# Four cross-attention layers on one Trainium2 core: side operations of the 64-wide attention spread over its steps, output projection two batches later, and fewer constant products in the last layer

## The edit

Three things are changed.

1. In `wide_attention` VectorE's side operations move so that most steps hold one: the small softmax to at 0, the reciprocal in two halves (the second half at 2), `scale_values` to at 3, 5, 6 and 7, the two halves of `normalise` to at 2 and 4, its bias to at 6, `measure` to at 4. `lower_values` goes from VectorE to GpSimd, one step after each `scale_values` (at 4, 6, 7 and 0), together with ScalarE's `upper_values`.
2. The output projection OP of a batch is issued two batches later instead of one, at 2, ahead of that step's other bank products, and VectorE takes it in the same step. The loop has three more steps.
3. In L3x the constant product is left out in every step that follows a step with a bank product. L0x keeps all of its own.

```
-        return range(-8, LAST_PAIR + 8)
+        return range(-8, LAST_PAIR + 11)
...
-        if at == 7 and 0 <= b - 1 < B:
-            out.append(("OP", b - 1))
+        if at == 2 and 0 <= b - 2 < B:
+            out.insert(0, ("OP", b - 2))
...
+SCALE_AT, UPPER_AT = (3, 5, 6, 7), (4, 6, 7, 0)
...
+            def lower_values(b, i):          # now in the GpSimd program
+                pool.wait_ge(u_hi_ready, 4 * b + i + 1)
+                at = b % 2 * PAIRS + 2 * i
+                pool.tensor_tensor(u_lo[:, 2 * i:2 * i + 2, :], u_sb[:, at:at + 2, :], u_hi[:, 2 * i:2 * i + 2, :],
+                                   ALU.subtract).then_inc(u_lo_ready, 1)
...
                 if 0 <= n < LAST_PAIR:
                     add_up(2 * n + 1)
+                if at in UPPER_AT and 0 <= b - 1 - (at == 0) < B:
+                    lower_values(b - 1 - (at == 0), UPPER_AT.index(at))
...
-                if at >= 4 and 1 <= b <= B:
-                    upper_values(b - 1, at - 4)
+                if at in UPPER_AT and 0 <= b - 1 - (at == 0) < B:
+                    upper_values(b - 1 - (at == 0), UPPER_AT.index(at))
...
                 for key in sh.uses(n - 1) if n > -8 else ():
-                    if key[0] != "MT" and key[0] != "R":
+                    if key[0] not in ("MT", "R", "OP"):
                         take(key)
-                if at >= 4 and 1 <= b <= B:
-                    lower_values(b - 1, at - 4)
+                if at == 2 and 1 <= b <= B:
+                    invert(b - 1, 1)
                 if 0 <= r < LAST_PAIR:
                     row_max(r, 1)
                 for key in sh.uses(n):
-                    if key[0] == "MT" or key[0] == "R":
+                    if key[0] in ("MT", "R", "OP"):
                         take(key)
-                if at == 6 and 1 <= b + 2 < B:
-                    normalise(b + 2)
-                if ipa and at == 6 and 0 <= b < B:
-                    small_softmax(b)
-                if at == 0 and 2 <= b <= B:
-                    measure(b - 2)
-                if at == 1 and 1 <= b <= B:
-                    invert(b - 1)
-                if 3 <= at < 7 and 1 <= b < B:
-                    scale_values(b - 1, at - 3)
-            take(("OP", B - 1))
+                if ipa and at == 0 and 0 <= b - 1 < B:
+                    small_softmax(b - 1)
+                if at == 1 and 1 <= b <= B:
+                    invert(b - 1, 0)
+                if at in SCALE_AT and 1 <= b < B:
+                    scale_values(b - 1, SCALE_AT.index(at))
+                if at in (2, 4) and 1 <= b + 2 < B:
+                    normalise(b + 2, at // 2 - 1)
+                if at == 4 and 0 <= b - 2 < B - 1:
+                    measure(b - 2)
+                if at == 6 and 1 <= b + 2 < B:
+                    add_bias(b + 2)
             measure(B - 1)
...
+    def filled(self, n):                     # class Narrow
+        return self.fill_always or not self.bank_uses(n - 1)
...
-                keep_busy(n + LEAD, sh.lead_fill if n < HG else sh.step_fill if n < STEPS else 0)
+                keep_busy(n + LEAD, sh.lead_fill if n < HG else sh.step_fill if n < STEPS and sh.filled(n) else 0)
```

More of the change, by code:

```diff
@@ L86, with __init__ @@
 class Narrow:
[L89 removed]
+    def __init__(self, name, clip, bias, mask, out_bias, gate, opening_fill, lead_fill, step_fill, fill_always):
+        self.fill_always = fill_always
         self.opening_fill, self.lead_fill, self.step_fill = opening_fill, lead_fill, step_fill
@@ L718, in _ @@
                     break
-                sp.wait_ge(r_step, b + 1)
+                sp.wait_ge(r_step, 2 * (b + 1))
                 if b:
@@ L861, in _ @@
                     if p >= 2 * PAIRS:
-                        full(act, ("OP", p // PAIRS - 2))
+                        act.wait_ge(u_lo_ready, 4 * (p // PAIRS - 2) + p % PAIRS // 2 + 1)
                     act.copy(u_sb[:, p % (2 * PAIRS), :], u_ps[:, 0, :]).then_inc(u_ready, 1)
@@ L1078, in small_softmax, with normalise, add_bias @@
                                   ALU.mult).then_inc(ipa_step, 1)
-            def normalise(b):
-                if b:
+            def normalise(b, t):
+                if b and t == 0:
                     full(dve, ("XT", b - 1))
[L1083 to L1087, removed]
+                at = b * QT + t
+                ins = dve.tensor_scalar(xn[:, t, :], x_res[:, at, :], mv[:, at, 0:1], rstd[:, at:at + 1],
+                                        ALU.subtract, ALU.mult)
+                if t == QT - 1:
+                    ins.then_inc(xn_ready, 1)
+            def add_bias(b):
                 x = x_res[:, b * QT:(b + 1) * QT, :]
@@ L1108, in measure, with invert @@
                     dve.bn_aggr(after[1][:, t, :], after[0][:, t, :])
[L1110 to L1115, removed]
-                if b < B - 1:
+            def invert(b, half):
+                cols = slice(half * P, (half + 1) * P)
+                if half == 0:
+                    dve.wait_ge(sums_taken, b + 1)
+                    if b:
+                        dve.wait_ge(r_written, 64 * b)
+                dve.reciprocal(r_sum[:, cols], sums[:, cols]).then_inc(r_step, 1)
+                if half == 0 or b < B - 1:
                     return
-                dve.wait_ge(r_step, b + 1)
+                dve.wait_ge(r_step, 2 * B)
                 dve.tensor_scalar(r_hi[:, :], r_sum[:, :], R_SCALE, None, ALU.mult).then_inc(r_ready, 1)
@@ L1151, in _ @@
             dve.wait_ge(rstd_ready, 2)
-            normalise(0)
+            for t in range(QT):
+                normalise(0, t)
+            add_bias(0)
             for n in sh.steps():
```

11 lines of the change are left out of this document (3 added, 8 removed).

## The computation

```
x = x + tanh(g_xattn[0]) * _L0_xattn_ref(_layernorm(x), ctx, ...)   # heads 8 wide
x = x + tanh(g_ffn[0])   * _L0_ffn_ref(_layernorm(x), ...)
x = x + tanh(g_xattn[1]) * _L1_xattn_ref(_layernorm(x), ctx, ...)   # heads 64 wide, 4 extra context tokens
...
x = x + tanh(g_xattn[2]) * _L2_xattn_ref(_layernorm(x), ctx, ...)   # heads 64 wide
...
x = x + tanh(g_xattn[3]) * _L3_xattn_ref(_layernorm(x), ctx, mask, ...)   # heads 8 wide, masked
...
# the 64-wide attention (layers 1 and 2):
q, k, v = split(hidden @ Wq), split(ctx @ Wk), split(ctx @ Wv)
probs = softmax(einsum('bhsd,bhkd->bhsk', q, k) * scale)
out = einsum('bhsk,bhkd->bhsd', probs, v).reshape(B, S, 1024) @ Wo + bo
```

## The kernel as it stood

| | us |
|---|---|
| median of 3 runs | 2021.28 (2016.14, 2021.28, 2021.36) |
| profiled execution, its own time | 2020.53 |
| its span in the profile | 2018.7 |
| TensorE busy | 1759.0 (87%) |
| VectorE busy | 1358.9 (67%) |
| ScalarE busy | 1013.5 (50%) |
| GpSimd busy | 1004.1 (50%) |

### Profiler output for the unedited kernel

How to read it: one execution, slowest core, us unless ns; L and a number is a source line. 1 busy time by engine, 2 the same in 40 slices (tenths; PEclk the granted TensorE clock), 3 DMA queues, 4 the chain that set the end, 5 groups by cost and what they waited for, 6 DMA issues and landing times. The chain is left out here.

```text
span 2018.7 us, 42215 instructions
## 1 busy us (share of the span) xinstructions
PE 1759.0 (87%) x16466; PEld 1019.1 (50%) x16466; DVE 1358.9 (67%) x2366; ACT 1013.5 (50%) x1944; POOL 1004.1 (50%) x1372
## 2 busy tenths in 40 slices
PE   6999988969999999977948999999997799999335
PEld 2334343736666666655734666666664434444323
DVE  4799996666777777635455677777744568886571
ACT  1555544436566655544534655566653336666101
POOL 2388981137777767643044777777772111110026
PEclk9799999989999999987977999999997899999557
DMA  6411100300111111115010100111110022210302
GB/s 189 177 42 41 50 25 1 78 23 2 26 27 26 27 27 23 23 60 168 22 41 1 26 18 10 27 26 27 23 23 17 14 69 64 56 50 12 87 14 29
DMA packets 95688, 85.47 MB, mean 42 GB/s; under 512 B 13382, under 2 KB 85186, under 8 KB 95461
## 3 DMA queue, kind: packets, MB, share of 16 engines
q1 hardware_dynamic: 88481, 68.48, 13.2%
q10 hardware_dynamic: 3172, 10.10, 1.3%
q0 software_dynamic: 3840, 4.20, 1.1%
HBM read 65.74 MB, written 17.54 MB: 41 GB/s over the span
## 5 line engine op out<-in xcount | busy, mean ns | idle before, releaser
L1138 DVE TENSOR_REDUCE L2x_neg_max<-L2x_row_ps 128x2 f32<-128x1024 f32 x128 | 155.9, 1218 | 115.5 <-PE L2x_row_ps L962 115.5
L1138 DVE TENSOR_REDUCE L1x_neg_max<-L1x_row_ps 128x2 f32<-128x1016 f32 x128 | 154.8, 1210 | 113.7 <-PE L1x_row_ps L962 113.7
L752 POOL TENSOR_TENSOR L1x_fold<-L1x_probs 128x512 f32<-128x512 f32 x128 | 166.4, 1300 | 103.2 <-ACT L1x_probs L830 94.8
L752 POOL TENSOR_TENSOR L2x_fold<-L2x_probs 128x512 f32<-128x512 f32 x128 | 167.8, 1311 | 96.0 <-ACT L2x_probs L830 89.6
L359 ACT ACTIVATE L0x_probs<-L0x_st_ps 128x512 f32<-128x512 f32 x256 | 139.1, 595 | 133.3 <-PE L0x_st_ps L434 115.8
L830 ACT ACTIVATE L1x_probs<-L1x_st_ps 128x512 f32<-128x512 f32 x256 | 139.0, 595 | 120.4 <-PE L1x_st_ps L976 109.8
L830 ACT ACTIVATE L2x_probs<-L2x_st_ps 128x512 f32<-128x512 f32 x256 | 139.0, 595 | 116.6 <-PE L2x_st_ps L976 111.2
L359 ACT ACTIVATE L3x_probs<-L3x_st_ps 128x512 f32<-128x512 f32 x256 | 139.1, 596 | 73.5 <-PE L3x_st_ps L434 73.3
L558 DVE TENSOR_REDUCE L3x_neg_max<-L3x_row_ps 128x2 f32<-128x1024 f32 x128 | 156.1, 1221 | 27.1 <-PE L3x_row_ps L423 24.6
L558 DVE TENSOR_REDUCE L0x_neg_max<-L0x_row_ps 128x2 f32<-128x1024 f32 x128 | 155.0, 1214 | 17.5 <-PE L0x_row_ps L423 16.7
L994 PE MATMUL L2x_u_ps<-L2x_probs,L2x_vst 128*64 128x256 f32 x1024 | 124.7, 386 | 0.0
(11 more groups left out here) (629 smaller groups left out, 4810.8 us busy)
## 6 DMA issues: line engine op xcount, KB each, us to landing
L1x_r_wide<-scratch_r SPq DMA_DIRECT2D x14, 512.0 KB, 6.8
L2x_r_wide<-scratch_r SPq DMA_DIRECT2D x14, 512.0 KB, 6.9
L0w_up<-in_L_ffn_up_weights ACTq DMA_DIRECT2D x9, 512.0 KB
L0w_down<-in_L_ffn_down_weights ACTq DMA_DIRECT2D x9, 512.0 KB
L0x_kst<-scratch_L0x_k SPq DMA_DIRECT2D x8, 512.0 KB, 4.1
L3x_kst<-scratch_L3x_k SPq DMA_DIRECT2D x8, 512.0 KB, 4.3
scratch_L0x_k<-L0x_k_hi SPq DMA_DIRECT2D x16, 128.0 KB, 2.3
L0x_qst<-scratch_L0x_q SPq DMA_DIRECT2D x8, 256.0 KB, 2.8
```

Of the source, the lines that this page charges most:

```text
L752: pool.tensor_tensor(fold[:, :, :], pr[:, 0:2, :], pr[:, 2:4, :], ALU.add).then_inc(fold_step, 1)
L1138: dve.tensor_reduce(neg_max[k % 4][:, t, r % 2, :], row_ps[:, :, 0:sh.keys], AXX, ALU.max, negate=True)\
```

## Forecast, written ahead of the run

TensorE was taken as full in L1x, L2x and L3x, so gains come only from its work or waits. Wide steps -20.3, tails with first batch +11, L3x -13 make -22.3 us: forecast 1999.0, range 1986 to 2012.

## On the chip

Change in run time: -1.3%.

The changed kernel took 1991.04 us in the median of four runs (1984.76 to 2000.34), the kernel before 2019.51 of its four: a ratio of 0.9865, 95% interval 0.9821 to 0.9908. The execution profiled took 1993.19, with a span of 1991.4.

The account below looks back on a forecast made before the run.

Parts of the forecast that it names:

- the wide steps: Steady part of L1x and L2x: five batches in each layer give back 2.03 us of TensorE waiting, 20.3 us gained.
- the tails: Ends of L1x and L2x: 5.7 and 4.7 us longer; with the first batch 12.4, taken as 11 (3 to 20).
- the late scalings: First batch of L1x and L2x: no OP hides the reciprocal's second half, so the first scaling waits; 1 us a layer.
- The subtraction on GpSimd: L1x and L2x: 1.15 us each, 32 a layer, 37 us, costing nothing in the steady part; POOL's idle sixth covers it.
- The rival lock: L1x and L2x: GpSimd and VectorE lock each other, scalings take 3.0 us, 24 us lost; 2023, no change; chance 0.10.
- the projection's part: Tails, OP between sums and R: 0.3 us at full clock; 2.5 us taken in L2x and 3.5 in L1x.
- L3x's constant products: L3x: leaving out 74 of 124 constant products saves 13 us, bounds 8 and 23.
- The 30 behind MT: L3x, constant products left out after the short transposes MT: 0.11 us saved each, before TensorE waits for ACT.
- the other 38, 0.26 on average: L3x, constant products left out behind XT, K, V, S, R and OP: 0.26 us saved each on average.
- The rival that all 74 count at 0.31: L3x's left-out products give 22 us and the tails cost only 3: 1982 us; chance 0.13.
- The slower rival: L3x without its constant products falls to half clock; a quarter of it costs 46 us: 2045; chance 0.07.
- a clock below 1.00 between 1650 and 1850: Sign of being wrong: the granted clock falls in that stretch, where L3x was predicted to stay at 1.00.

Follow-up runs that it names:

- the wide half: The changed kernel with L3x's constant products put back, so only the changes to L1x and L2x remain, against the kernel before: 1999.72 us, ratio 0.9906.

## Afterwards

### Why the prediction was right, and where it was not

**The total** came out at 1991 against 1999. Every term of the sum had the right sign, and the sizes were off: by the marks of the stages, -22.4 for the wide steps (-20.3 predicted), +3.6 for the tails (+11 with the late scalings), -9.6 for L3x (-13), together -28.4 in place of -22.3. The median fell by 28.5. That the total lay 8 us off and no more owes something to luck: the wide steps and the tails erred by 9.5 us to one side, L3x by 3.4 to the other. And the tails' 3.6 is that of one execution; the other three with the wide half lost 6.2 to 7.4.

**The wide steady part.** "Each of five batches in two layers gives back 2.03 us": the normalisation alone gave 2.02 at each such step of L2x and 1.98 in L1x. That term and its mechanism are shown, by putting the normalisation at 2 (the wait goes) and by moving the projection but leaving the normalisation at 6 (the wait stays). The 20.3 became 22.4: the normalisation alone gave 20.5, of which 0.5 at the first step at 7 of L1x; the two steps that share the projection are together 0.3 us shorter in L1x (15.55 against 15.85) and 0.1 in L2x (14.81 against 14.91) with it at 2, in six batches, which no term had; the late scaling took 0.4 back. Waits for maxima of L1x count 10.2 in the earlier trace rows, but only 7.9 of them lie in the steady part, with 1.6 before OP.

**The first batch's late scaling**, 1 us a layer: 0.4 us in L2x, one step at 4 of 6.72 against 6.33, and nothing in L1x. In the second execution it was 0.3 and 0.2.

**The subtraction on GpSimd**, 1.15 us by the earlier trace rows. By line in the changed kernel, GpSimd's subtraction, and VectorE's scaling:

```profile
L785 POOL TENSOR_TENSOR L2w_wv<-L2x_u_sb,L2w_wk x32: 1152/1156/1604, 1159.4 to 1504.6; 128x512 f16<-128x512 f32 x32
```

```profile
L1141 DVE TENSOR_TENSOR L2x_u_sb<-L2x_u_sb,L2x_r_wide x28: 679/682/1784, 1151.2 to 1479.7; 128x512 f32<-128x512 f32 x28
```

The price was right, 1.156. The cover that the prediction named, "POOL's idle sixth", was the wrong one: with the projection at 7 the same subtractions cost some 8 us a batch, on an engine busy for 70%. The cover is the projection's new place, which the prediction had costed only as a thing of its own. It had not asked which step's probabilities stand ahead of the last subtraction in GpSimd's order.

**The rival lock** of GpSimd and VectorE falls. The scaling went from a median of 1.51 to 0.68, shorter and not longer, with more work on GpSimd. The Trainium skill (SBUF — State Buffer, Who interferes with whom) states that a VectorE instruction with two SBUF inputs and a GpSimd instruction that reads SBUF contend for an exclusive lock. The bias addition, two inputs as well, went from a median of 0.43 us before to 1.48 in the changed kernel: that fits the rule. That the place of an instruction decides whether it meets GpSimd is my reading of it; no run moved one alone. Neither was on TensorE's path, which has one wait of 0.3 us left in the steady part of L2x.

**The tails**, the worst-sized term: 4.7 and 5.7 us, with the late scalings taken as 11 together. Four executions with the wide half gave 3.0 to 4.1 for L1x and 0.5, 3.2, 3.3 and 3.4 for L2x. The parts: the last fold comes 0.2 to 0.4 later (1 predicted). From the start of the sums to R it was 0 us more in the first tail shown above, where sums and projection both ran at full clock, and 1.8 to 2.0 more in the other three of L2x and all four of L1x (2.5 and 3.5 predicted, with 0.3 for the full clock). In those the sums took 2.41 to 3.64 us in place of 1.93. From R to the final projection it was 0.8 to 1.0 more (1.2 predicted). So the term that was mis-sized is the projection's part. The prediction priced the projection at half clock (5.3 us) and the sums at full. It was rather the sums that lost the clock: the projection behind them took 3.4 to 4.2 us in L1x, where 3.4 is full clock, and 2.8 to 3.7 in L2x, where 2.8 is.

**L3x's constant products**, 13 us, were 9.6. The 30 behind MT gave 0.13 on average (0.11 predicted), and that it came so close is in part luck. In a batch in the middle the one at h 1 gave 0.13, which is the mechanism predicted; those at h 5 and 9, ahead of a step with a bank product, gave 0.22, and the one at h 13 nothing, since MT there waits for k_lo to be read from the bank that it shares with K. The six behind Q gave nothing, as predicted: 0.21 is saved and the next step, at h 4, waits 0.21 longer for u_sb. The mis-sized part is "the other 38, 0.26 on average": by the change of the steps at h 0, 6, 8, 10, 12 and 14 they gave 0.07 to 0.22, 0.15 on average, because leaving the product out saves 0.2 us or less there and not 0.31. By these steps 30 x 0.13 + 38 x 0.15 make the 9.6 us. The rival that all 74 count at 0.31 falls with it. The slower rival, that they hold the clock, is refuted for L3x's rows, which ran at 1.00 without any after the opening steps. Behind the rows it is not: one sign that the prediction named for being wrong, a clock below 1.00 between 1650 and 1850, does show in the second execution of the changed kernel (0.50 from 1823.8 to 1834.0), where the way to the next layer is some 4 us longer, and not 46.

### What to carry to other kernels

When an engine that is 70% busy makes a full one wait, look for the step that carries several long operations and move one of them; its share of busy time need not fall. Before work goes to an engine with room, ask what stands ahead of it in that engine's order at the step whose result is wanted: the price is set by when the last piece is done, not by the idle share. Where TensorE waits in lead-ins and ends, constant products can pay: here some 13 to 17 us by the stages, next to 20 for the one operation that was moved out of the crowd and 2 for the rest of the reordering. Where TensorE is full, each costs 0.1 to 0.3 us.

### What was not expected of the hardware

L3x's rows ran at 1.00 with and without constant products, and yet behind the last row the clock fell to 0.51 for 20 us in the one execution traced without any, and to 0.50 for 10 us in four of eight with half of them. In one traced execution, ten constant products ahead of the first step of L1x and of L2x, and two ahead of each half of the rows of the first four steps, went with the whole lead-in at 1.00, in both layers, where the twelve other traced executions have 0.79 to 0.94. A constant product behind a bank product costs 0.21 us at full clock, and 0.31 only where a plain step's values come ahead of it.
